# One attention batch's reciprocals, broadcast and att_n some steps sooner, the rope later, gathers and spreads moved in the DMA queue

**Profiler page.** One profiled execution on the slowest core, in us unless ns is written; L12 is line 12 of the kernel. 1 busy time (PEld: TensorE's weight loads), 2 busy tenths in 40 slices (PEclk: granted clock), 3 DMA queues, 4 the chain that ended last, 5 costly groups with the idle time before them and its releaser, 6 DMA issues.

```text
span 752.0 us, 18487 instructions
## 1 busy us (share of the span) xinstructions
PE 720.5 (96%) x6600; PEld 228.5 (30%) x6600; DVE 667.0 (89%) x1120; ACT 621.7 (83%) x1219; POOL 403.6 (54%) x690
## 2 busy tenths in 40 slices
PE   3789999999999999999999999999999999999996
PEld 1223233233333323333333333333323333323234
DVE  4589998999999899999989999998999999899944
ACT  0138988989888898988988898898898989898993
POOL 4174528384654838465473946547393654723324
PEclk9559999999999999999999999999999999999999
DMA  6633443644544453554545455454435545433201
GB/s 215 165 102 98 147 121 101 166 113 144 147 140 127 133 158 101 160 143 129 138 138 143 100 166 141 137 132 145 130 100 184 132 129 131 140 112 79 63 18 29
DMA packets 78555, 95.85 MB, mean 127 GB/s; under 512 B 15360, under 2 KB 50176, under 8 KB 78464
## 3 DMA queue, kind: packets, MB, share of 16 engines
q1 hardware_dynamic: 78464, 94.67, 44.4%
HBM read 47.22 MB, written 38.76 MB: 114 GB/s over the span
## 4 chain that ended last, share of the span: by engine, by line
PE 68%; DVE 23%; DMA 4%; issue 2%; POOL 1%; SPq 1%; ACT 0%; POOLq 0%; DVEq 0%
PE o_ps L491 26%; DVE neg_max L733 21%; PE r_ps L476 17%; PE t_ps L467 10%; PE r_ps L502 5%; PE r_ps L544 4%; PE r_ps L520 2%; PE r_ps L507 2%; DMA att<-rcp_scr 1%; DVE sums L758 1%; DMA rcp_scr<-den_rcp 1%; PE r_ps L514 1%; DMA qk_swap<-qk_raw 1%; DMA qk_slot<-qk_scr 0%; DVE last_rcp L764 0%
## 5 line engine op out<-in xcount | busy, mean ns | idle before, releaser
L733 DVE TENSOR_REDUCE neg_max<-r_ps 128x1 f32<-128x512 f32 x1024 | 625.8, 681 | 57.4 <-PE r_ps L476 56.9
L639 ACT ACTIVATE probs<-t_ps 128x512 f32<-128x512 f32 x1024 | 549.5, 597 | 16.0 <-PE t_ps L467 7.9
L476 PE MATMUL r_ps<-qk_slot 48*128 48x512 bf16 x1024 | 321.2, 391 | 14.5 <-DMA qk_slot<-qk_scr 12.5
L491 PE MATMUL o_ps<-probs,v_slot 128*32 128x256 f32 x4096 | 326.5, 391 | 0.8 <-issue 0.8
L467 PE MATMUL t_ps<-qk_slot 51*128 51x512 bf16 x1024 | 307.0, 383 | 0.0
L476 PEld LDWEIGHTS r_ps<-qk_slot 48*128 48x128 bf16 x1024 | 72.9, 94 | 240.3 <-DVE neg_max L733 107.7
L491 PEld LDWEIGHTS o_ps<-probs,v_slot 128*32 128x32 f32 x4096 | 81.1, 108 | 182.8 <-issue 142.7
L821 POOL TENSOR_TENSOR rope_b<-qk_swap,cos_sin 128x512 f32<-128x512 f32 x30 | 38.1, 1270 | 78.6 <-DMA qk_swap<-qk_raw 78.6
L840 POOL CAST max_parts<-neg_max 128x16 bf16<-128x16 f32 x64 | 12.7, 198 | 120.3 <-DVE neg_max L733 120.3
L467 PEld LDWEIGHTS t_ps<-qk_slot 51*128 51x128 bf16 x1024 | 63.0, 94 | 10.6 <-ACT probs L639 4.2
L899 POOL TENSOR_TENSOR sq<-z 128x512 f32<-128x512 f32 x30 | 31.2, 1040 | 49.6 <-ACT z L674 49.6
(11 more groups left out here) (92 smaller groups left out, 406.1 us busy)
## 6 DMA issues: line engine op xcount, KB each, us to landing
qk_slot<-qk_scr SPq DMA_DIRECT2D x256, 128.0 KB, 3.6
qk_scr<-parts SPq DMA_DIRECT2D x32, 384.0 KB, 3.0
qk_scr<-parts SPq DMA_DIRECT2D x32, 256.0 KB, 3.2
qk_swap<-qk_raw SPq DMA_DIRECT2D x30, 256.0 KB, 3.5
o_scr<-o_sum SPq DMA_DIRECT2D x30, 256.0 KB, 2.0
x_all<-x_t SPq DMA_DIRECT2D x16, 256.0 KB, 3.1
qk_scr<-parts SPq DMA_DIRECT2D x32, 128.0 KB, 3.1
att<-o_scr SPq DMA_DIRECT2D x15, 256.0 KB
```

Of the source, the lines that this page charges most:

```text
L476: pe.matmul(r_ps[:, ring_bank("score"), :], qk_slot[rows, m % SLOTS, 0, u, P * c:P * c + P], qk_slot[rows, m % SLOTS, 1, u, :], start=True ...
L491: mm = pe.matmul(o_ps[32 * j:32 * j + 32, cols], v_slot[:, m % V_SLOTS, c, j, :], probs[:, c, j // 2, j % 2, cols], start=(c == 0 and m % ...
L639: act.activation(probs[:, c, u, h, :], t_ps[:, n % T_BANKS, :], ACT.Exp, scale=SCALE).then_inc(p_ready, 1)
L733: dve.tensor_reduce(neg_max[:, m % 3, h, u, c:c + 1], r_ps[:, next(score_banks), :], AX.X, ALU.max, negate=True).then_inc(s_read, 1)
```

**Timings so far.**

- median of three runs: 755.3 us (754.72 to 756.69)
- the profiled execution: 753.77 us, its span 752.0 us
- granted TensorE clock: 0.973 of full, mean
- PE busy: 720.5 us, 96%
- DVE busy: 667.0 us, 89%
- ACT busy: 621.7 us, 83%
- POOL busy: 403.6 us, 54%
- DMA queue of SyncE: 94.67 MB, 44.4% of 16 engines' span

**Computes.**

```python
# x: (16, 512, 128); 16 heads of 8; all float32
xq, xk, xv = x @ wq.T, x @ wk.T, x @ wv.T          # split in heads
xq, xk = rope(xq), rope(xk)
scores = einsum('bqhd,bkhd->bhqk', xq, xk) / sqrt(8)
probs = softmax(scores, axis=-1)
out = einsum('bhqk,bkhd->bqhd', probs, xv).reshape(B, S, 128) @ wo.T
x = layernorm(x + out)
x = layernorm(x + x @ sign(weight).T)
```

**Change tried.** The reciprocal of the denominators goes from step 43 of its batch to 41, their store from 45 to 42, the broadcast load from 47 to 44, and att_n from 50 to 47. The rope's 14 operations go from steps 14 to 27 (counted modulo 32) to 16 to 29, the spread from step 28 to 30. Gathers go from 22 steps ahead of their stage to 26 and are written last among these transfers of a step, behind the maxima rows, the stores, the broadcast and the spread. The loop starts at -26 instead of -22 for this. The second products keep their two halves.

```diff
--- before.py
+++ after.py
@@ -32,7 +32,7 @@
 
 LEAD = 16
 PV_LAG = 4
-FIRST, LAST = -22, STAGES * STEPS + 9 * STEPS
+FIRST, LAST = -26, STAGES * STEPS + 9 * STEPS
 SLOTS = 6
 V_SLOTS = 4
 RING = 4
@@ -376,9 +376,6 @@
                             max_t[3 * MAXIMA * h:3 * MAXIMA * h + 3 * MAXIMA, m % 2, :],
                         ).then_inc(mrow_done[m % 2], 16)
 
-                if (m := stage_at(at, 0, -22)) is not None:
-                    gather(m)
-
                 if (m := stage_at(at, 1, 5)) is not None and m % 2 == 1 and m < STAGES - GROUPS:
                     j, b = m // 2, m // GROUPS
                     sp.wait_ge(o_read, j + 1)
@@ -399,24 +396,27 @@
                     sp.dma_start(att[:, 0, :], o_scr[b & 1, :, :, :, 0:HD, :].rearrange("q j a d c -> d (q j a) c")) \
                         .then_inc(att_in_done, 16)
 
-                if (b := batch_at(at, 5, 5)) is not None and b < BATCH - 1:
+                if (b := batch_at(at, 5, 2)) is not None and b < BATCH - 1:
                     sp.wait_ge(rcp_ready, b + 1)
                     if b:
                         sp.wait_ge(att_in_done, b * 32)
                     sp.dma_start(rcp_scr.rearrange("q (e f) -> (q e) f", f=BATCH_DENS), den_rcp[:, :]) \
                         .then_inc(rcp_out_done, 16)
 
-                if (b := batch_at(at, 5, 7)) is not None and b < BATCH - 1:
+                if (b := batch_at(at, 5, 4)) is not None and b < BATCH - 1:
                     sp.wait_ge(rcp_out_done, (b + 1) * 16)
                     sp.dma_start(att[:, 1, :], rcp_scr.unsqueeze(0).to_broadcast([HD, HEADS, SEQ])) \
                         .then_inc(att_in_done, 16)
 
-                if (b := prepared_at(at, -5, 4, 3)) is not None:
+                if (b := prepared_at(at, -5, 6, 4)) is not None:
                     sp.wait_ge(rope, rope_count(b, 1, ROPE_STEPS))
                     if b >= 2:
                         sp.wait_ge(s_full, (b - 1) * GROUPS * 2 * STEPS)
                     for side in range(2):
                         spread(b, side)
+
+                if (m := stage_at(at, -4, 6)) is not None:
+                    gather(m)
 
                 if (b := batch_at(at, 9, 0)) is not None and b < BATCH - 1:
                     sp.wait_ge(norm, (b + 1) * NORM_STEPS)
@@ -744,7 +744,7 @@
                 if first_dens_at(at):
                     dve.wait_ge(last_dens_full, 1)
                     dve.reciprocal(last_rcp[:, 0, :], r_ps[:, dens_bank, :]).then_inc(last_rcp_ready, 1)
-                if (b := batch_at(at, 5, 3)) is not None and b < BATCH - 1:
+                if (b := batch_at(at, 5, 1)) is not None and b < BATCH - 1:
                     dve.wait_ge(den_in_done, (b + 1) * 16)
                     if b:
                         dve.wait_ge(rcp_out_done, b * 16)
@@ -877,10 +877,10 @@
                     stage_values(m)
                 for side in range(2):
                     for step in range(ROPE_STEPS):
-                        if (b := prepared_at(at, -7 + (6 + side * ROPE_STEPS + step) // STEPS, (6 + side * ROPE_STEPS + step) % STEPS,
-                                                  -12 + side * ROPE_STEPS + step)) is not None:
+                        if (b := prepared_at(at, -6 + (side * ROPE_STEPS + step) // STEPS, (side * ROPE_STEPS + step) % STEPS,
+                                                  -10 + side * ROPE_STEPS + step)) is not None:
                             rotate(b, side, step)
-                if (b := batch_at(at, 6, 2)) is not None and b < BATCH - 1:
+                if (b := batch_at(at, 5, 7)) is not None and b < BATCH - 1:
                     pool.wait_ge(att_in_done, (b + 1) * 32)
                     if b:
                         pool.wait_ge(mixed_full, b)
```

**After the run.** Change in run time: +3.3%.

The kernel took 780.4 us (median of 4 runs, 778.78 to 782.13) against 755.9 us before (median of 4 runs again, 754.72 to 756.69), a ratio of 1.0326 with a 95% interval of 1.0299 to 1.0353. The span of the profiled execution went from 752.0 to 778.8 us, 26.8 us more, with the same instructions.

The account below looks back on a forecast made before the run. TensorE, busy 96% of the span, was taken to set the pace. New waits of about 1.5 us in 14 batches, 21 us, less a quarter, added about 16 us: 771 us predicted, range 754 to 784.

Parts of the forecast that it names:

- the sooner att_n holds the split, and the split TensorE: GpSimd's queue: att_n and rope_a delay the maxima split; TensorE's transpose waits about 1.5 us, 21 us over 14 batches.
- a quarter, some 5 us: Deduction from the 21 us of new TensorE waits over 14 batches, leaving about 16 us added.
- The first ground: Reason for taking off a quarter: the broadcast may land sooner in a queue that is otherwise arranged.
- The second did: Reason for taking off a quarter: TensorE regains its small waits on VectorE.
- the late rope might push the next split too: GpSimd: the rope that starts late may delay the next split of the maxima, for some tenths of a us more.
- a sooner att_n could take away under 1 us: TensorE's mixed product: its wait is the only one sooner att_n could remove, under 1 us over the whole run.
- gathers and spreads could be moved at no cost: Transfer queue: gathers and spreads are not waited for in the steady part, so moving them behind the maxima rows gains nothing.

**Why the prediction held, and where its terms were off.**

The prediction was 771 us with a range of 754 to 784, slower; the kernel took 780.4 us against 755.9. The main cause is the order of work on GpSimd. att_n was put ahead of the split of the maxima, at a point where its broadcast load is still under way, and GpSimd works through its instructions in order. With att_n alone moved right behind the split, and the rest of the change kept, the kernel took 749.5 us: 31 us for the place of one instruction in the queue.

- That the sooner att_n holds the split, and the split TensorE, held. The prediction took 5.2 us from the issue of the broadcast to its landing, then att_n, the first rope operation and the split, and a wait of about 1.5 us in each of 14 batches, 21 us. In the trace after, the broadcast took 5.28 us in one batch and 4.4 to 5.6 us in all 15, 5.0 in the mean, and the wait was 22.6 us in 14, 1.6 us in the mean. With only the reciprocals' chain (reciprocal, store, broadcast, att_n) moved sooner the kernel took 776.7 us, with 21.6 us of the same wait in 14.
- The prediction took a quarter, some 5 us, off these 21, because the broadcast might land sooner and because TensorE would regain small waits on VectorE. The first ground hardly held: the broadcast was issued 2.6 us sooner, as forecast, and took about as long as before. The second did: from the delayed transpose to the next one it took 11.3 us, where the clock stayed full, against 11.5 before, some 3.4 us in all 14. Together with a start-up 1.0 us shorter, which the prediction had not named, this comes near the 5 us; that the size fits is in part luck.
- A term was missing: TensorE's clock. Behind five of the 14 waits, those of 1.55, 1.86, 2.15, 2.24 and 2.50 us, the granted clock was half for some 3 to 4 us. The time from that transpose to the next was 12.7 us there and 11.3 us behind the others, so this is 5 times 1.4, or 7 us. Without it the kernel would have taken about 773 us instead of 780. The Trainium skill, "TensorE: Matmul & The Clock Gate", section "HAM oscillation — how this bites in real kernels", describes a loop whose waits, of some 3 to 5 us, bring the array back to its lower clock each time; here waits of 1.55 to 2.50 us did it, and only some of them: one of 1.70 us left the clock alone.
- The sum, from the starts of the transposes in both traces: up to the delayed transpose the stretches grew by 24.5 us in 15 batches, of which 22.6 are the listed waits (the other 1.9 are small delays ahead of them and one of 0.4 us in the last batch). Behind it they grew by 3.5 us, 7 of clock less 3.4 regained. The start-up was 1.0 us shorter, everything else 0.2 us shorter. That makes 26.8 us, which is what the span grew by.
- That the late rope might push the next split too did not come: in the batch read, that split ended at 401.60 and its transpose started at 401.74, without a wait, and the list has none in any batch.
- That a sooner att_n could take away under 1 us was wrong, though it did not touch the forecast. With att_n behind the split, the rest of the change made the kernel 5.5 us faster than before (749.5 against 755.0 us; 3.9 us between the two profiled executions). The traces show where: the mixed product started 1.30 us after the transposed maxima, against 1.85 and 1.65 in two batches before, where it had waited for att_n (0.48) or for VectorE (0.28). From this transpose to the next there were 11.2 instead of 11.5 us in most batches, 4.1 us in 14. The forecast had counted only the waits put down to att_n, 0.9 us, and not the 2.9 us put down to VectorE in the same place. Which of the moves brings this, the sooner reciprocal or another, was not tried alone.
- That gathers and spreads could be moved at no cost held: in the run of 749.5 us they were moved, and TensorE waited for none of them after the start-up. The rope was not free. With the reciprocals' chain as before, and only rope, spread and gathers moved, the kernel took 764.3 us, 9.7 more than before: two rope operations then stood between the split and att_n, and the mixed product waited 14.0 us for att_n.

**What to carry to other kernels.**

An instruction that waits for a transfer belongs in an in-order queue behind everything that somebody else needs sooner; an engine that is half idle can still set the pace through the order of its queue. So before moving such a wait ahead, compute when its transfer lands and what stands behind it, with the slack of each consumer: here the split had 1.5 us and came 3.1 us later in the batch read, 1.5 of slack and about 1.6 of waiting. Nor should it stand further back than its own consumer allows: with att_n two rope operations behind the split, the other moves kept, the kernel took 763.2 us, against 749.5 with att_n right behind it. And price each new stall of TensorE with what may come behind it: 14 stalls of 1.6 us brought 7 us more at half clock.

**What was not expected of the hardware.**

- A short stall can be followed by half clock. From 90 us to the tail no stretch of the kernel before was below full clock; after, it was in five places behind stalls of 1.55 to 2.50 us; but not behind one of 1.70 us and eight of 0.99 to 1.68 us. With only the reciprocals' chain moved sooner, a stall of 2.06 us left the clock at full, and one of 1.72 us did not. So the length of the stall alone does not decide.
- The broadcast of 256 KB, eight copies of a 32 KB array in DRAM, loaded into 128 partitions, took 5.3, 4.9 and 5.2 us from issue to landing in three batches of two kernels, while a spread of 384 KB took 2.9 us by the page of the kernel after. Four gathers of 128 KB were issued right behind the broadcast, and no run took them away. The Trainium skill, "DMA: Bandwidth & Descriptors", section "Rules for kernel authors", says that a transfer whose outermost dimension has c elements, c under 16, is confined to at most c of the 16 engines; no run here changed the shape of this load, whose outermost dimension is 8.
- Two small row copies of 6 KB each held TensorE for 26.2 us in 14 waits once they stood in SyncE's queue behind that broadcast, and so also behind the wait for the store ahead of it; ahead of the broadcast they held nothing.
- With att_n right behind the split, GpSimd stood idle for 8.5 us in front of the split. Behind it stood a rope operation whose swap had been issued 7.8 us before the split began, and a swap took 3.7 us to land in the median. The Trainium skill, "TensorE: Matmul & The Clock Gate", section "Architectural detail: the array is 16× 32×32, not 1× 128×128", calls the queues of VectorE and ScalarE strictly first in, first out, and that of GpSimd so for each of its cores; the trace agrees.
